# One first-layer chunk ahead of block 7's weighted sums in a fused attention and expert layer

**Trace summary.** The page is one execution under the profiler, slowest core; times in us unless marked ns, Lnnn a source line. Parts: engine busy times, 40 slices in busy tenths (PEclk is TensorE's granted clock), DMA queues, the critical chain, the costliest instruction groups (busy, mean ns, idle before and its releaser), DMA issues.

```text
span 888.6 us, 23429 instructions
## 1 busy us (share of the span) xinstructions
PE 817.4 (92%) x9332; PEld 549.1 (62%) x9332; DVE 516.8 (58%) x1526; ACT 460.6 (52%) x754; POOL 175.3 (20%) x176
## 2 busy tenths in 40 slices
PE   3287779999999999999999999999999999999995
PEld 2254656666666667676666666676666666676662
DVE  6073664757575665757566665657566666646321
ACT  1042256474655557374746556374746556473740
POOL 5400111120313031221213031221213031211111
PEclk9587599999999999999999999999999999999998
DMA  8888078686858678776948677775858686780210
GB/s 252 219 200 201 19 209 191 168 190 179 202 160 219 169 193 190 192 183 170 219 151 214 166 190 185 206 179 171 207 163 212 162 212 147 215 188 4 61 60 14
DMA packets 207442, 151.78 MB, mean 171 GB/s; under 512 B 123209, under 2 KB 189649, under 8 KB 203233
## 3 DMA queue, kind: packets, MB, share of 16 engines
q1 hardware_dynamic: 205024, 133.46, 60.7%
q0 software_dynamic: 2304, 16.78, 5.1%
HBM read 95.02 MB, written 50.99 MB: 164 GB/s over the span
## 4 chain that ended last, share of the span: by engine, by line
PE 66%; DMA 14%; ACT 9%; issue 5%; DVE 3%; SPq 2%; POOL 0%; POOLq 0%; ACTq 0%; DVEq 0%
PE y_ps L406 18%; PE o_ps L349 6%; DMA selected<-kv_table,index 6%; PE s_ps L310 5%; PE s_ps L264 5%; PE s_ps L338 4%; PE s_ps L266 4%; PE s_ps L265 4%; ACT hid L958 4%; DMA kv_chosen<-selected 4%; PE o_ps L356 4%; DMA kv_table<-stage 2%; PE v_ps L329 2%; PE a_ps L379 2%; DMA vals<-kv_chosen 2%
## 5 line engine op out<-in xcount | busy, mean ns | idle before, releaser
L406 PE MATMUL y_ps<-hid,w2s 128*128 128x512 f32 x480 | 235.1, 600 | 0.0
L922 ACT ACTIVATE prob<-s_ps 128x1024 f32<-128x1024 f32 x128 | 131.1, 1024 | 150.1 <-PE s_ps L338 149.9
L655 DVE TRANSPOSE_TENSOR_REDUCE rmax<-s_ps 128x16 bf16<-128x512 f32 x256 | 168.1, 698 | 64.2 <-PE s_ps L310 64.1
L958 ACT ACTIVATE hid<-s_ps,b1s 128x512 f32<-128x512 f32 x256 | 171.4, 687 | 38.5 <-PE s_ps L266 35.1
L1048 POOL TENSOR_TENSOR yT<-yT,gate_cols 128x512 f32<-128x512 f32 x48 | 61.5, 1281 | 293.7 <-DVE gate_cols L751 293.3
L264 PE MATMUL s_ps<-xnhi,w1hi 128*128 128x512 f32 x256 | 113.2, 442 | 1.4
L310 PE MATMUL s_ps<-qdiag,keys 128*128 128x256 f32 x512 | 94.6, 308 | 19.5 <-DMA keys<-kv_chosen 19.5
L664 DVE TENSOR_REDUCE nmax<-v_ps 128x64 bf16<-128x256 bf16 x128 | 54.1, 423 | 96.5 <-PE v_ps L329 96.4
L406 PEld LDWEIGHTS y_ps<-hid,w2s 128*128 128x128 f32 x480 | 83.0, 192 | 43.9 <-issue 40.0
L915 ACT COPY vaug<-v_ps 128x128 f32<-128x128 f32 x128 | 34.0, 265 | 140.0 <-PE v_ps L322 140.0
L266 PE MATMUL s_ps<-xnhi,w1lo 128*128 128x512 f32 x256 | 101.3, 396 | 0.0
(11 more groups left out here) (143 smaller groups left out, 1030.6 us busy)
## 6 DMA issues: line engine op xcount, KB each, us to landing
qdiag<-q_table SPq DMA_DIRECT2D x128, 128.0 KB, 4.0
kv_chosen<-selected SPq DMA_DIRECT2D x32, 512.0 KB, 5.4
keys<-kv_chosen SPq DMA_DIRECT2D x32, 512.0 KB, 5.1
gate_cols<-gates SPq DMA_DIRECT2D x64, 256.0 KB, 4.3
kv_table<-stage SPq DMA_DIRECT2D x16, 768.0 KB, 3.9
q_table<-qpair SPq DMA_DIRECT2D x16, 512.0 KB, 3.0
xs<-in_x SPq DMA_DIRECT2D x16, 256.0 KB, 5.7
kv_table<-stage SPq DMA_DIRECT2D x16, 256.0 KB, 3.0
```

Source lines behind the costliest of these rows:

```text
L406: ins = pe.matmul(dst[:], w2s[:, n, :], hid[:, n, :], start=(c == 0), stop=(c == C - 1))
L655: v.tensor_reduce(rmax[m % 2][:, :, half * P // 2:half * P // 2 + HH].rearrange("p k h -> p h k"), s_ps[m % 2][:, half * N:(half + 1) * N] ...
L922: act.activation(prob[m % 2][:].rearrange("p h s -> p (h s)"), s_ps[m % 2][:], ACT.Exp, scale=SCALE).then_inc(exped, 1)
L958: act.activation(hid[:, k, :], up_ps[up_bank(k)], ACT.Gelu, bias=b1s[:, k:k + 1]).then_inc(gelued, 1)
```

**Starting point.**

| what | before |
|---|---|
| time, median of 3 runs | 890.05 us (888.75 to 891.67) |
| profiled execution: time, span | 890.45 us, 888.6 us |
| PE (TensorE matmul) busy | 817.4 us, 92% |
| DVE (VectorE) busy | 516.8 us, 58% |
| ACT (ScalarE) busy | 460.6 us, 52% |
| POOL (GpSimd) busy | 175.3 us, 20% |
| granted TensorE clock, mean | 0.962 |

**Computes.**

```python
def attention(x):                     # x: (16, 512, 128)
    q, k, v = heads(x @ qkv_w.T)      # 16 heads of 8
    c = einsum('bhmd,bhnd->bhmn', blockmean(q), blockmean(k)) * SCALE   # 8 x 8 blocks of 64 rows
    block_mask = (c >= top1(c)) | eye(8)
    scores = where(block_mask, q @ k.T * SCALE, -inf)
    return softmax(scores) @ v @ proj_w.T + proj_b

def experts(x):
    topk_vals, topk_idx = top_k(x @ wr + br, 2)
    gates = softmax(topk_vals)
    h = gelu(einsum('nd,edh->enh', x, w1) + b1)      # first layer, 4 x 512 wide
    y = einsum('enh,ehd->end', h, w2) + b2           # second layer
    return sum over the two chosen e of gates * (y_e - c_e + c_sum)   # c: gelu(b1) @ w2 + b2

x = x + attention(layernorm(x))
x = x + experts(layernorm(x))
```

**Patch.** The first of the sixteen chunks (k = 0) is issued by TensorE ahead of the weighted sums of block 7, and not behind them and the projection of the pair before. The last pair's turn, second turn and projection, the turn of the gates and that of the output each stand one chunk later in the list. ScalarE copies the last pair's attT behind five GELUs in place of four. Nothing is computed otherwise.

```diff
@@ tensor
+                if b >= 1:
+                    c_up(b - 1, 0)
                 weighted(b, M - 1)
                 o_project(b, T - 2)
                 for k in range(UPS):
-                    if b >= 1:
+                    if b >= 1 and k >= 1:
                         c_up(b - 1, k)
-                    if k == 1:
+                    if k == 2:
                         o_rows(b, T - 1)
-                    if k == 3:
+                    if k == 4:
                         o_columns(b, T - 1)
-                    if k == 5:
+                    if k == 6:
                         o_project(b, T - 1)
-                    if k == 6 and b >= 1:
+                    if k == 7 and b >= 1:
                         c_gates(b - 1)
-                    if k == 8 and b >= 2:
+                    if k == 9 and b >= 2:
                         c_turn(b - 2)
                     if k == (UP_SPREAD if b >= 1 else 0) and b + 1 < B:
                         begin(b + 1)
```

**Outcome.** The edit hardly moved the run time (+0.37%).

| what | before | after |
|---|---|---|
| time, median of 36 runs each | 890.03 us (887.07 to 895.56) | 893.71 us (891.08 to 896.63) |
| ratio | | 1.0037 [1.0026, 1.0048] |
| profiled execution: time, span | 890.45, 888.6 us | 895.45, 893.4 us |
| granted TensorE clock, mean | 0.962 | 0.964 |

The kernel is slower by 0.37%, some 3.3 us; the medians alone stand 3.7 us apart. The granted clock is nearly the same in both profiles, so it is not the cause. The range of 886.6 to 893.2 us misses it by half a microsecond, and "no change" is wrong.

The account below looks back on a forecast made before the run. The prediction took TensorE as queued almost without gaps at the block's end. It summed -2.6 us of filled wait and 15 x 0.15 us of new wait to about -0.3 us: 889.8 us, range 886.6 to 893.2.

Parts of the forecast that it names:

- no change: Whole kernel: gain given back in the same stretch, about -0.3 us; chance 0.52 of a time within 0.3%.
- The wait ahead of the weighted sums: Block 7: TensorE could go on at 477.57, not 477.74; 0.17 us a block, about 2.6 us in 15 blocks.
- ScalarE's chain moves by 0.6 us and by one more GELU: Behind block 7's weighted sums: attT copy's end goes from 482.93 to 484.12, by 0.61 + 0.58 us.
- TensorE waits some 0.15 us for it: Last pair's projection: TensorE comes at about 484.0, before the attT copy ends; 0.4 us to spare before.
- 15 x 0.15 us: Term of the sum: TensorE's wait at the last pair's projection, 0.15 us a block, set against -2.6 us.
- The whole 0.17 us of the filled wait is won: Ahead of block 7's weighted sums: no work added or removed, so 0.17 us a block, about 2.6 us, is gained.
- a copy that is in time everywhere: Case at the last pair's projection: if the attT copy is never late, the time is 887.5 us.
- The fifth chunk gets its bank: Chunks beside ScalarE's GELUs: first GELU ends at 481.66, fifth chunk wants its bank at about 481.8, just in time.
- VectorE and GpSimd have slack: Behind the last pair's projection: their last add starts at 488.10, the next maximum waits until 490.58.
- strongest way to slower: GELUs at 0.70 us each, attT copy ends near 484.7, TensorE loses 0.6 us a block: about 896.5 us; slower: 0.22.

Follow-up runs that it names:

- the early copy: The changed kernel with ScalarE's attT copy put back behind four GELUs, TensorE's order as changed: 891.25 us, ratio 1.0012 [0.9993, 1.0030].

**Why the prediction was wrong.**

It said that the first chunk would fill 0.17 us of waiting ahead of block 7's weighted sums, and that the last pair's projection would then wait about 0.15 us for ScalarE's attT copy, so that nothing would be left: 889.8 us, no change. Measured were 893.71 us against 890.03, ratio 1.0037 [1.0026, 1.0048].

Two terms of its sum were mis-sized. The wait was booked at its idle time, 0.15 us a block, and cost 0.25 us. The filled hole was booked as 0.17 us won, and 0.06 us were left of it.

**The main cause of the slower time is TensorE's stop at the last pair's projection: 0.25 us in each of 15 blocks, 3.7 us.** The chunk ahead makes the weighted sums 0.63 us later, ScalarE's chain of oT copy, table load (1.28 us) and GELUs shifts by the same 0.63 us, a fifth GELU (0.58 us) now stands ahead of the attT copy, and the copy ends 7.93 us after the last shift (L338 of block 7), where TensorE would want it at about 7.84. With the copy put back behind four GELUs the stop was gone and the ratio 1.0012 [0.9993, 1.0030]; with the projection one chunk later it was gone as well, 1.0015 [0.9996, 1.0034]; with the projection one chunk sooner the stop grew, the block with it by 0.72 us, and the ratio was 1.0112 [1.0082, 1.0143]. The chunk ahead alone, where TensorE idles 0.34 us there and not 0.15 and the block is 0.11 us longer than in the changed kernel, took 1.0048 [1.0029, 1.0067]; the later turns alone, where the copy is in time, 1.0009 [0.9992, 1.0027].

Point by point:

- *The wait ahead of the weighted sums is worth 0.17 us and not the 0.8 us of the weight-load side: right.* They start 0.63 us later with a chunk of 0.78 us ahead of them, so 0.15 us was won there.
- *ScalarE's chain moves by 0.6 us and by one more GELU: right.* The copy's end was put at 484.12 on the clock of the trace before, 7.91 us after the last shift; it came at 7.93.
- *TensorE waits some 0.15 us for it: right as idle time, and here the sum failed.* The term "15 x 0.15 us" left out that the stop also costs behind the projection. In the flow, the next chunk starts 0.14 us after the projection; after a stop it starts 0.24 us after it, in the changed kernel, in the one with the chunk alone, and in the one with the projection sooner, and in none of the kernels without the stop. The stop costs 0.25 us and not 0.15. That is 1.5 us of the 3.6 us between forecast and measurement of the change.
- *The whole 0.17 us of the filled wait is won: no, and this is the larger miss.* The first chunk of a run takes 0.78 us, those behind it 0.70. The chunk ahead makes one run more, so of the 0.15 us won 0.09 is spent on the next chunk: the third chunk starts 3.77 us after the last shift, where TensorE before had done the same work at 3.83. The gain is 0.06 us a block and not 0.17, which is 1.7 us of the 3.6. The prediction gave 887.5 us, a ratio of 0.997, for a copy that is in time everywhere; the two kernels with the chunk ahead in which it was in time measured 1.0012 and 1.0015, and both intervals lie above 0.997. That this is the cost of the torn run and not of the later sums was only read off the rows. With the first chunk set between the weighted sums and the projection instead, the time did not rise (1.0006 [0.9992, 1.0021]), because there the projection got cheaper by the same 0.1 us.
- *The fifth chunk gets its bank (the half of a score buffer that it writes) just in time: nearly.* It takes 0.73 us and not 0.70, 0.03 us a block, 0.4 us in all.
- *VectorE and GpSimd have slack: right.* VectorE's last add ends 1.1 us ahead of the next maximum.

The sum with the measured terms is -0.06 + 0.03 + 0.25 = +0.22 us a block, 3.3 us in 15 blocks; timed were 3.3 us (0.0037 of 890). The prediction had the mechanism and two terms too kind; a small third stood at nothing. And its "strongest way to slower" asked for a copy 0.6 us late, when 0.1 us was enough.

The weight-load rows (PEld) suggest why a stop costs more than its idle time. PEld before:

```profile
483.13 0.42 PEld L368 LDWEIGHTS v_ps<-wproj,attT 128*128 128x128 f32 x2
483.48 0.19 PEld L264 LDWEIGHTS s_ps<-xnhi,w1hi 128*128 128x128 f32 x1
```

PEld after:

```profile
486.65 0.30 PEld L368 LDWEIGHTS v_ps<-wproj,attT 128*128 128x128 f32 x2 [0.42 <-ACT attT L939]
486.87 0.19 PEld L264 LDWEIGHTS s_ps<-xnhi,w1hi 128*128 128x128 f32 x1
```

attT is the projection's weight. Before, its load starts 0.23 us ahead of its matmul (483.13 and 483.36), behind the chunk that is still running. After, it cannot start before the copy has ended, and matmul and load start together (486.66 and 486.65). The same is seen with no stop on the copy, where the projection of the pair before follows the weighted sums: load and matmul start together, and the next chunk comes 0.24 us later (478.56). So the 0.10 us goes with a load that was not ahead, whatever held it. Before, PEld and PE:

```profile
478.32 0.30 PEld L368 LDWEIGHTS v_ps<-wproj,attT 128*128 128x128 f32 x2
478.32 0.49 PE L368 MATMUL v_ps<-wproj,attT 128*128 128x128 f32 x2
```

No run sets the load alone apart; this reading rests on the rows. The Trainium skill, "TensorE: Matmul & The Clock Gate", section "Architectural detail: the array is 16× 32×32, not 1× 128×128", says that TensorE's queue can pull weight loads ahead of matmuls in flight; by that rule the trace agrees, with 0.23 us ahead where nothing waits and 0.01 us where the copy is late. It gives no price for a stop, which is why the 0.24 us against 0.14 had to come from rows.

What stays open: why the two kernels without the stop are not timed some 0.1% faster, as their median blocks would have it (0.7 and 0.5 us, which lies just under both intervals), and why the projection one chunk sooner cost 10 us against the kernel before and not the 14.1 us of 15 median blocks. Late loads of selected keys and values differ between the traces by amounts that fit the early copy (2.7 us against 0.9 before) and part of the rest, but no run isolates them.

**What to carry to other kernels.**

When work is moved ahead of a wait, follow what the wait released, and not only what waited: here a 0.17 us hole was filled with 0.78 us of work, and the 0.6 us went onto the chain of another engine that came back to TensorE with 0.4 us to spare. When TensorE's slack at a join turns negative, count what its restart adds (here 0.10 us) beside the idle time; where that slack comes out near zero, as the 0.15 us short here, this join can decide the sign. A hole that is filled is not all won either: here the moved chunk made one run of matmuls more, and 0.09 of 0.15 us went into that. If such a join is made late, move the consumer one step further, or the producer one place up in its own engine's order: either took the loss away here.

**What the runs showed of the hardware.**

- Three fp32r matmuls of 512 columns (L264 to L266) start 0.23 us apart in a run. After another kind of matmul, the second starts 0.32 us after the first (486.90 to 487.22 after the change), so the first chunk of a run takes 0.78 us and a later one 0.70.
- The projection (two matmul rows of 128 columns) holds TensorE 0.14 us between two chunks (483.36 to 483.50 before). Behind a stop (486.66 to 486.90 after), or behind the 32 narrow matmuls of the weighted sums (478.32 to 478.56 before), it is 0.24 us.
- ScalarE's GELUs of 128x512 stand 0.58 us apart when their inputs wait (five in 3.00 us, 0.69 us for one), so a backlog is worked off faster than the length of one GELU tells. The table load between exp and GELU took 1.28 us in each trace. The Trainium skill, "ScalarE activation tables: per-element evaluation and per-set limits", section "What a function is on this engine", gives 1283 ns for it; the trace agrees.
